# One phase in place of two: the first layer norm joined with the scatter pass of a two-layer graph network

## The chip, the core and the metric

The kernel runs on one core of one Trainium2 chip. The metric is the device time of one execution in microseconds (us). The kernel before takes 3603.36 us, the median of three runs (3598.51 to 3614.43 us). Five engines work side by side: TensorE (PE in the rows), VectorE (DVE), ScalarE (ACT), GpSimd (POOL) and SyncE (SP, which issues DMA transfers and computes nothing). They meet only through semaphores.

## The reference

Two layers of message passing over the same 100,000 edges of 6,250 nodes with 128 features, each followed by a residual sum and a layer norm:

```python
edge_index = jnp.stack([src, dst]); edge_index_t = jnp.stack([src, dst], axis=1)
x = _layernorm(x + _L0_gnn_ref(x, edge_attr_16, W_node, W_edge, attn_vec, edge_index))   # attention, softmax per dst, elu
x = _layernorm(x + _L1_gnn_ref(x, edge_attr_128, edge_index_t))
# _L1_gnn_ref(r, e, a):
rij = r[a[:, 0]] * e                                   # rows of src, times the edge's features
rji = r[a[:, 1]] * e                                   # rows of dst, times the edge's features
out = segment_sum(rij, a[:, 1]) + segment_sum(rji, a[:, 0])
```

The edges come sorted by `dst`. So `r[dst]` and the sums into `dst` are local, while `r[src]` and the sums into `src` are not.

## The kernel before, in words

Nodes are padded to 49 blocks of 128 (`BLOCKS`), edges to 784 tiles of 128 (`TILES`). 16 tiles are a group (`G = 16`), so there are 49 groups (`GROUPS`). A group is worked on in four quarters (`QUADS`) of four tiles. Edges whose `dst` falls outside their tile's own block of nodes are done again in 48 further tiles, three more groups: `ALLG` is 52.

The phases run one after the other, and at the end of each a barrier stops all engines: `phase_order`, `phase_nodes`, `phase_attend` (the first layer's messages), `phase_norm1`, `phase_scatter`, `phase_collect`, `phase_norm2`. The change touches the fourth and the fifth.

`phase_norm1` (line 1319) takes the summed messages `m.acc` and `m.acc_odd`, divides by the softmax denominator (lines 1373 to 1376, VectorE), applies elu (1355 and 1357 on ScalarE, 1385 on VectorE), adds the node's own `x` (1387) and takes statistics (1390). This is done in seven steps of seven blocks. Then blocks are scaled in place: VectorE scales the first 24 (1404), ScalarE the other 25 (1362). The result `m.x1` lies where `acc_odd` lay, so rows call it `acc_odd`. SyncE loads `x` through a buffer of two steps (1342; the third load waits until step 0 has been added), and at the end writes both halves of `m.x1` to memory as `X1` (1344 and 1346; `x_rows` in the rows). Only the collect phase reads `X1`.

`phase_scatter` (line 1496) computes `x1[dst] * edge_attr` for every edge and writes it to memory at the edge's place in the order of `src`. For a group g:

- SyncE loads the edges' `dst` numbers, each repeated over all partitions (`dstR`, line 1476), and their features (`ea_s`, line 1478). Each has two buffers of a group.
- ScalarE puts the numbers of the nodes in a PSUM bank (1598) and copies the `src` numbers next to the rows, one copy per quarter (1609).
- VectorE compares the two into a one-hot matrix `OT` of 16 tiles (1654).
- TensorE multiplies `OT` with the blocks of `x1`, 8 matmul records per quarter, picking the blocks by a table read into registers (1682).
- VectorE multiplies a quarter's product with the features into `cross` (1659).
- GpSimd issues one indirect DMA per tile, 16 in a group (1583): 128 rows of 576 bytes go to the places that `idx` names, in `rows_by_src`.

`cross` has two buffers as well. A quarter of group g is overwritten only when the same quarter of group g-2 has landed in memory (`put_before`).

Before the first group, VectorE computes `idx` from `posn` (1617 to 1622, with numbers that GpSimd makes at 1572) and clears the unused columns of `cross` (1623). The places are also turned by seven matmuls against the identity (1631 on VectorE, 1672 on TensorE, 1592 on ScalarE) and written to memory (`places`, 1557); the three last groups read them back from there (1565). On TensorE, VectorE and ScalarE the groups 0 and 1 are written out, the groups 2 to 47 are a loop of the engine (`pairs`), and the last ones are written out again. SyncE's loads lie inside a branch (line 383) on whether the edges were sorted.

Of the kernel before, what the change touches and what calls it, by code (L numbers as in the profile page):

```python
# [31 lines left out]
P = 128  # L32
# [1286 lines left out]
def phase_norm1(nc, m):  # L1319
    with ExitStack() as ctx:  # L1320
        sb = lambda name, shape, dt=F32: ctx.enter_context(nc.sbuf_tensor(name, shape, dt))
        sem = lambda name: ctx.enter_context(nc.semaphore(name))
        S = NODE_STEP
        e, add = sb("e", [P, 2, S, FEAT]), sb("add", [P, 2, S, FEAT])
        rec = sb("rec", [P, S, HEADS])
        stats = sb("stats", [P, BLOCKS, 6])
        sums, gaps, shift, var, dev, low = (sb(n, [P, BLOCKS]) for n in ("sums", "gaps", "shift", "var", "dev", "low"))
        eps = sb("eps", [P, 1])
        x_in = [sem(f"x_in_n{k}") for k in range(2)]
        x_added, y_ready, e_ready, relu_done = (sem(n) for n in ("x_added", "y_ready", "e_ready", "relu_done"))  # L1330
        chain, var_ready, dev_ready, low_ready, by_dve, by_act = m.norm
        xv = m.x.rearrange("(b p) f -> p b f", p=P)
        X1v = m.X1.rearrange("(b p) f -> p b f", p=P)
        HALVES = BLOCKS // 2

        with nc.Block() as block:
            @block.sync
            def _(sp):
# [4 lines left out]
                sp.wait_ge(by_dve, HALVES)  # L1343
                sp.dma_start(X1v[:, 0:HALVES, :], m.x1[:, 0:HALVES, :]).then_inc(m.x1_out, 16)
                sp.wait_ge(by_act, BLOCKS - HALVES)
                sp.dma_start(X1v[:, HALVES:BLOCKS, :], m.x1[:, HALVES:BLOCKS, :]).then_inc(m.x1_out, 16)

            @block.scalar
            def _(act):
                for n in range(NODE_ITERS):  # L1350
                    k = n % 2
                    act.wait_ge(y_ready, n + 1)
                    if n >= 2:
                        act.wait_ge(x_added, n - 1)
                    nc.scalar.activation(e[:, k, :, :], m.x1[:, S * n:S * (n + 1), :], ACT.Relu, scale=-1.0).then_inc(relu_done, 1)
                    act.wait_ge(relu_done, n + 1)
                    nc.scalar.activation(e[:, k, :, :], e[:, k, :, :], ACT.Exp, scale=-1.0).then_inc(e_ready, 1)
                act.wait_ge(var_ready, 1)
                nc.scalar.activation(dev[:, :], var[:, :], ACT.Sqrt, bias=eps[:, 0:1]).then_inc(dev_ready, 1)
                act.wait_ge(low_ready, 1)  # L1360
                for b in range(HALVES, BLOCKS):
                    nc.scalar.activation(m.x1[:, b, :], m.x1[:, b, :], ACT.Identity, bias=low[:, b:b + 1], scale=dev[:, b:b + 1]).then_inc(by_act, 1)

            @block.vector
            def _(dve):
                v = nc.vector
                link = Chain(dve, chain)
                v.memset(eps[:, :], EPS_LN)

                def mean_of_messages(n):  # L1370

                    here = slice(S * n, S * (n + 1))
# [20 lines left out]
                for n in range(NODE_ITERS):  # L1393
                    mean_of_messages(n)
                    if n:
                        residual(n - 1)
# [551 lines left out]
```

## Time and profile before

| | |
|---|---|
| median of 3 runs | 3603.36 us (3598.51 to 3614.43) |
| the profiled execution, its own time | 3607.91 us |
| its span in the profile | 3606.0 us |
| busy share of the span: PE, DVE, ACT, POOL | 53%, 54%, 28%, 67% |
| mean granted TensorE clock | 0.674 |
| first norm | 1333.4 to 1392.1 us from the span's start |
| scatter | 1392.6 us to about 2485 us |

The profiled execution took 1.91 us more than its span, and 4.55 us more than the median. The busy shares are means over seven phases with different limits, so what a change in one phase is worth has to be read inside that phase. Times of rows are microseconds from the start of the span. In the part that matters here GpSimd issues transfers back to back, and the others wait.

### The profile page before, as it was taken

The page shows a single profiled execution, that of the slowest core. Times are in us where ns is not written, and L with a number is a line of the kernel's source. Part 1 is how long each engine was busy: PE and PEld are TensorE (multiplying, and loading weights), DVE is VectorE, ACT ScalarE, POOL GpSimd, SP SyncE. Part 2 cuts the span into 40 slices and gives each one's busy share as a digit, 9 for nine tenths or more (in the row PEclk, how much of TensorE's full clock was granted, in tenths as well). Part 3 has the DMA queues.
Part 4 walks back from the last instruction along what each step waited for, and adds up shares of the span by engine and source line. Part 5 has one row for each costly group of instructions (what it writes and reads, how often), then busy time and mean ns, then how long its engine had stood idle before and what let it go on. Part 6 is the DMA issues. An engine that isn't in the chain of part 4 may idle for free. (4 is left out here: it accounts for less than half of the span.)

```text
span 3606.0 us, 51751 instructions
## 1 busy us (share of the span) xinstructions
PE 1925.3 (53%) x9969; PEld 1767.9 (49%) x9970; DVE 1959.8 (54%) x4937; ACT 1021.7 (28%) x2896; POOL 2424.4 (67%) x2502
## 2 busy tenths in 40 slices
PE   4177777777777761433334333322555555565652
PEld 3176777677777651322323222222555545555552
DVE  3966676766666565222222222223666766666675
ACT  0144444444444442000000000001333333333341
POOL 0777776766666301777777777777777777777772
PEclk8567666766666665666655666665877777767776
DMA  3333333333333105666656566565666565665653
GB/s 91 70 70 71 69 66 64 68 66 64 66 65 61 40 23 144 176 168 154 168 155 163 162 156 169 159 126 147 161 166 161 155 172 151 169 159 151 175 135 86
DMA packets 693439, 436.55 MB, mean 121 GB/s; under 512 B 187156, under 2 KB 651310, under 8 KB 693166
## 3 DMA queue, kind: packets, MB, share of 16 engines
q1 hardware_dynamic: 610578, 258.30, 30.4%
q0 software_dynamic: 79872, 173.96, 17.9%
q8 instruction: 84, 1.38, 0.2%
q10 hardware_dynamic: 2716, 1.37, 0.1%
q14 instruction: 189, 1.55, 0.1%
HBM read 355.41 MB, written 77.99 MB: 120 GB/s over the span
## 5 line engine op out<-in xcount | busy, mean ns | idle before, releaser
L780 POOL DMA_INDIRECT ring<-h_rows,src_idx x784 | 759.0, 968 | 307.5 <-issue 231.8
L1583 POOL DMA_INDIRECT rows_by_src<-cross,idx_s x784 | 759.3, 968 | 266.1 <-issue 229.5
L1767 POOL DMA_INDIRECT got_rows<-x_rows,src_idx x784 | 765.6, 976 | 244.5 <-issue 235.9
L1682 PE MATMUL bank<-acc_odd,OT_s 128*128 x1664 | 373.2, 392 | 681.2 <-issue 611.2
L1682 PEld LDWEIGHTS bank<-acc_odd,OT_s 128*128 128x128 f32 x1664 | 321.6, 274 | 732.9 <-issue 726.4
L1860 PE MATMUL bank<-got_rows,O_c 128*128 128x128 f32 x1664 | 352.8, 379 | 491.2 <-DVE got_rows L1835 467.5
L1860 PEld LDWEIGHTS bank<-got_rows,O_c 128*128 128x128 f32 x1664 | 307.5, 277 | 532.1 <-DVE got_rows L1835 463.4
L1825 DVE TENSOR_TENSOR acc<-acc,bank 128x128 f32 x1664 | 463.6, 287 | 179.7 <-issue 118.4
L1659 DVE TENSOR_TENSOR cross<-ea_s,bank 128x512 f32<-128x512 f32 x208 | 143.0, 688 | 740.4 <-DMA rows_by_src<-cross,idx_s 696.7
L1779 ACT ACTIVATE OS_c<-const,nrel_c 128x128 f32<-128x128 f32 x832 | 263.3, 387 | 710.7 <-DVE nrel_c L1798 710.7
L1187 PEld LDWEIGHTS bank<-sdst,OT_b 128*128 128x128 f32 x1664 | 300.9, 267 | 187.7 <-issue 185.1
L1187 PE MATMUL bank<-sdst,OT_b 128*128 x1664 | 297.7, 305 | 168.6 <-ACT OT_b L822 166.3
L1205 PE MATMUL bank<-ring,O_b 128*128 128x136 f32 x1664 | 362.7, 380 | 43.3 <-DVE acc_odd L1116 34.1
L1205 PEld LDWEIGHTS bank<-ring,O_b 128*128 128x128 f32 x1664 | 313.5, 270 | 53.5 <-DVE acc L1116 37.9
L1860 PE MATMUL bank<-srow,OS_c 128*128 128x128 f32 x1664 | 307.9, 347 | 0.0
L1609 ACT COPY cross<-srcT 128x4 f32 (+1 forms) x196 | 38.0, 197 | 912.5 <-DMA rows_by_src<-cross,idx_s 912.5
L1116 DVE TENSOR_TENSOR acc<-acc,bank 128x136 f32 x416 | 123.3, 296 | 311.3 <-PE bank L1205 240.4
L1860 PEld LDWEIGHTS bank<-srow,OS_c 128*128 128x128 f32 x1664 | 291.9, 263 | 0.0
L822 ACT COPY OT_b<-bank 128x512 f32<-128x512 f32 x208 | 117.9, 587 | 549.6 <-PE bank L1171 542.2
L801 ACT ACTIVATE O_b<-const,nrel_b 128x128 f32<-128x128 f32 x832 | 263.5, 389 | 4.2 <-PE bank L1205 4.2
L1835 DVE TENSOR_TENSOR got_rows<-got_rows,ea_c 128x512 f32<-128x512 f32 x208 | 143.1, 688 | 165.2 <-DMA got_rows<-x_rows,src_idx 152.8
L1171 PE MATMUL bank<-const,O_b 128*128 128x128 f32 x832 | 178.2, 368 | 1.3 <-ACT O_b L805 1.3
(278 smaller groups left out, 2250.3 us busy)
## 6 DMA issues: line engine op xcount, KB each, us to landing
srow<-rows_by_src SPq DMA_DIRECT2D x98, 576.0 KB
dstR<-in_dst SPq DMA_DIRECT2D x98, 512.0 KB, 8.4
ea_s<-in_ea SPq DMA_DIRECT2D x98, 512.0 KB, 11.8
ea_c<-in_ea SPq DMA_DIRECT2D x98, 512.0 KB
ring<-h_rows,src_idx POOLq DMA_INDIRECT x784
rows_by_src<-cross,idx_s POOLq DMA_INDIRECT x784, 2.3
got_rows<-x_rows,src_idx POOLq DMA_INDIRECT x784
ef<-in_ea SPq DMA_DIRECT2D x49, 128.0 KB, 3.2
```

Of the source, the lines that this page charges most:

```text
L780: nc.gpsimd.indirect_dma_start(ring[:, x % RING, s, :], None, m.H, bass.IndirectOffsetOnAxis(ap=at, axis=0)).then_inc(rows_in[x % RING], 16)
L801: last = nc.scalar.activation(O[:, g % 2, s, :], iota, ACT.Abs, bias=nrel[:, G * g + s:G * g + s + 1])
L1171: last = nc.tensor.transpose(bank[q % 2][:, u * P:(u + 1) * P], O[:, b.a % 2, QUAD * q + u, :], ident)
L1187: last = nc.tensor.matmul(bank[2][:, s * W:(s + 1) * W], OT[:, q % 2, u, :], m.sdst[:, bass.ds(blocks[u], 1), 0:W].rearrange("p b h -> p ( ...
L1205: nc.tensor.matmul(slot(u), O[:, g % 2, s, :], ring[:, g % RING, s, :], start=True, stop=True).then_inc(agg_psum[u], 1)
L1583: nc.gpsimd.indirect_dma_start(m.S, bass.IndirectOffsetOnAxis(ap=at, axis=0), cross[:, k, s, :], None).then_inc(put[k][q], 16)
L1682: last = nc.tensor.matmul(bank[q][:, u * P:(u + 1) * P], OT[:, k, QUAD * q + u, :], m.x1[:, bass.ds(blocks[u], 1), :].rearrange("p b f -> ...
L1767: nc.gpsimd.indirect_dma_start(got_rows[:, k, s, :], None, m.X1, bass.IndirectOffsetOnAxis(ap=at, axis=0)).then_inc(got[k][q], 16)
L1779: last = nc.scalar.activation(OS[:, k, s, :], iota, ACT.Abs, bias=nrel[:, k, s:s + 1])
L1825: v.tensor_tensor(a, a, part[:, u * P:(u + 1) * P], ALU.add).then_inc(done, 1)
L1835: v.tensor_tensor(part, part, ea[:, k, QUAD * q:QUAD * (q + 1), :], ALU.mult).then_inc(fwd_ready, 1)
L1860: last = nc.tensor.matmul(bank[3 * side + n % 3][:, u * P:(u + 1) * P], one_hot[:, s, :], rows[:, s, 0:FEAT], start=True, stop=True)
```

## The change

The norm and the scatter become one phase without a barrier between them. Its parts:

- SyncE issues all seven loads of `x` at once, into a buffer of 49 blocks, behind them the branch and the loads of groups 0 and 1, then the two writes of `X1`, then group 2. The norm's first addition of `x` waits for all seven loads (`x_in`, 16 times 7).
- VectorE scales 27 blocks and ScalarE 22 (`SCALED`); the second norm's constants follow.
- `idx` and the clearing of `cross` go from VectorE to GpSimd, as nine instructions during the norm.
- The seven turns of the places stand behind groups 1 to 7 instead of ahead of group 0; their write follows SyncE's loads of group 8, and they are read back from group 10 on.
- ScalarE prepares groups 0 and 1 ahead of the norm.
- TensorE waits for ScalarE's 22 blocks, then takes group 0.
- The loops of TensorE, VectorE and ScalarE are written out.

On SyncE, at the border of the two phases (the rows of the branch's side for unsorted edges, `dst_ordered`, which stand first and are the same as the other side's). Before:

```order
L1342 DMA add<-in_x 128x7x128 x2
L1342 DMA add<-in_x 128x7x128 [waits x_added] x5
L1344 DMA x_rows<-acc_odd 128x24x128 [waits by_dve]
L1346 DMA x_rows<-acc_odd 128x25x128 [waits by_act]
L1336 UNCONDITIONAL_BRANCH
L1537 UNCONDITIONAL_BRANCH [waits barrier_Pool_Activation_PE_DVE_SP_release]
L382 TENSOR_LOAD unsorted
L382 ISA x2
L383 COMPARE_AND_BRANCH
L1476 DMA dstR<-dst_ordered 128x8x128 x2
L1478 DMA ea_s<-ea_ordered 128x8x128 x2
```

SyncE at the same place, now:

```order
L1490 DMA add<-in_x 128x7x128 x7
L382 TENSOR_LOAD unsorted
L382 ISA x2
L383 COMPARE_AND_BRANCH
L1388 DMA dstR<-dst_ordered 128x8x128 x2
L1390 DMA ea_s<-ea_ordered 128x8x128 x2
L1388 DMA dstR<-dst_ordered 128x8x128 x2
L1390 DMA ea_s<-ea_ordered 128x8x128 x2
L1474 DMA x_rows<-acc_odd 128x27x128 [waits by_dve]
L1476 DMA x_rows<-acc_odd 128x22x128 [waits by_act]
L1388 DMA dstR<-dst_ordered 128x8x128 [waits s_back]
L1388 DMA dstR<-dst_ordered 128x8x128
```

The loads of groups 0 and 1 have moved ahead of the writes of `X1`, and the barrier between them is gone.

On VectorE, from the end of the norm to the first product, before:

```order
L1613 UNCONDITIONAL_BRANCH [waits barrier_Pool_Activation_PE_DVE_SP_release]
L1617 CAST idx_s<-posn 128x784
L1618 TENSOR_TENSOR away<-dstT,baseB 128x784
L1619 TENSOR_SCALAR gone<-away 128x784 [waits s_link]
L1621 CAST aside_f<-aside 128x48 [waits aside_ready,s_link]
L1622 COPY_PREDICATED idx_s<-gone,aside 128x784
L1623 MEMSET cross 128x32x15
L1631 COPY turned_s<-posn 128x2x4x16
L1631 COPY turned_s<-posn 128x2x4x16 [waits pos_psum] x5
L1631 COPY turned_s<-posn 128x16 [waits pos_psum]
L1654 TENSOR_TENSOR OT_s<-dstR,bank 128x2048 [waits s_node,s_in0]
L1659 TENSOR_TENSOR cross<-ea_s,bank 128x4x128 [waits s_spread] x4
```

VectorE from the norm's scaling on, now:

```order
L1603 TENSOR_SCALAR acc_odd<-acc_odd,shift,dev 128x128 x27
L1626 TENSOR_TENSOR OT_s<-dstR,bank 128x2048 [waits s_node,s_in0]
L1631 TENSOR_TENSOR cross<-ea_s,bank 128x4x128 [waits s_spread] x4
L1626 TENSOR_TENSOR OT_s<-dstR,bank 128x2048 [waits s_node,s_in1]
L1631 TENSOR_TENSOR cross<-ea_s,bank 128x4x128 [waits s_spread] x4
L1641 COPY turned_s<-posn 128x2x4x16
L1626 TENSOR_TENSOR OT_s<-dstR,bank 128x2048 [waits s_spread,s_node,s_in0]
```

The comparison of group 0 follows the 27 scalings directly; the first turn comes behind group 1.

On GpSimd, ahead of the first indirect DMA, now (before, only the IOTA stood there):

```order
L1498 MEMSET cross 128x32x15
L1499 IOTA aside 128x800
L1501 TENSOR_TENSOR away<-dstT,baseB 128x784
L1502 ISA
L1502 TENSOR_SCALAR away<-away 128x784 [waits s_put_link]
L1503 TENSOR_TENSOR aside<-aside,posn 128x784 [waits s_put_link]
L1504 TENSOR_TENSOR away<-away,aside 128x784 [waits s_put_link]
L1505 TENSOR_TENSOR away<-away,posn 128x784 [waits s_put_link]
L1506 CAST idx_s<-away 128x784 [waits s_put_link]
L1507 TENSOR_TENSOR aside<-aside,posn 128x48 [waits s_put_link]
L1518 DMA rows_by_src<-cross,idx_s 104448x144 [waits s_col,s_back,s_put_link]
```

Seven of the nine read SBUF, and they run on an engine that stood still during the norm.

The diff, cut to its core:

```diff
-def phase_norm1(nc, m):
...
-                for n in range(NODE_ITERS):
-                    if n >= 2:
-                        sp.wait_ge(x_added, n - 1)
-                    sp.dma_start(add[:, n % 2, :, :], xv[:, S * n:S * (n + 1), :]).then_inc(x_in[n % 2], 16)
...
@@ phase_norm2
-        DVE1, ACT1 = BLOCKS // 2, BLOCKS - BLOCKS // 2
+        DVE1, ACT1 = m.scaled, BLOCKS - m.scaled
@@ phase_scatter
+        e, add = sb("e", [P, 2, S, FEAT]), sb("add", [P, BLOCKS, FEAT])
...
+        SCALED = m.scaled = 27
...
-        SPOTS_FROM = 4
+        SPOTS_FROM = 10
...
@@ sync
                         load(edges, g)
                         if g == 1:
+                            sp.wait_ge(by_dve, SCALED)
+                            sp.dma_start(X1v[:, 0:SCALED, :], m.x1[:, 0:SCALED, :]).then_inc(m.x1_out, 16)
+                            sp.wait_ge(by_act, BLOCKS - SCALED)
+                            sp.dma_start(X1v[:, SCALED:BLOCKS, :], m.x1[:, SCALED:BLOCKS, :]).then_inc(m.x1_out, 16)
+                        if g == SUPERS + 2:
                             sp.wait_ge(pos_ready, SUPERS + 1)
...
+                for n in range(NODE_ITERS):
+                    sp.dma_start(add[:, S * n:S * (n + 1), :], xv[:, S * n:S * (n + 1), :]).then_inc(x_in, 16)
@@ gpsimd
+                p.memset(cross[:, :, :, FEAT + 1:SW], 0.0)
+                p.iota(aside[:, :], pattern=[[0, TILES // ASIDE + 1], [P, ASIDE]], base=EDGES, channel_multiplier=1,
+                       allow_small_or_imprecise_dtypes=True)
+                link(p.tensor_tensor(away[:, :], m.dstT[:, :], m.baseB[:, 0:TILES], ALU.subtract))
+                link(p.tensor_scalar(away[:, :], away[:, :], P - 0.5, None, ALU.is_gt))
+                link(p.tensor_tensor(aside[:, 0:TILES], aside[:, 0:TILES], m.posn[:, :], ALU.subtract))
+                link(p.tensor_tensor(away[:, :], away[:, :], aside[:, 0:TILES], ALU.mult))
+                link(p.tensor_tensor(away[:, :], away[:, :], m.posn[:, :], ALU.add))
+                link(p.tensor_copy(idx[:, :], away[:, :]))
+                link(p.tensor_tensor(aside[:, G:G + RES], aside[:, G:G + RES], m.posn[:, G:G + RES], ALU.add))
@@ scalar
+                for g in range(2):
+                    lanes(g)
+                    columns(g)
...
+                for b in range(SCALED, BLOCKS):
+                    nc.scalar.activation(m.x1[:, b, :], m.x1[:, b, :], ACT.Identity, bias=low[:, b:b + 1], scale=dev[:, b:b + 1]).then_inc(by_act, 1)
+                for g in range(2, ALLG):
+                    lanes(g)
+                    columns(g)
+                    if g - 2 <= SUPERS:
+                        act.wait_ge(pos_psum, g - 1)
+                        nc.scalar.copy(posT[0:WIDTH(g - 2), g - 2, :], bank[4][0:WIDTH(g - 2), 0:P]).then_inc(pos_ready, 1)
@@ vector (norm, in residual)
+                    dve.wait_ge(x_in, 16 * NODE_ITERS)
+                    v.scalar_tensor_tensor(here, here, -1.0, add[:, S * n:S * (n + 1), :], ALU.add, ALU.add).then_inc(x_added, 1)
@@ vector (groups, behind a group's products)
+                    if 1 <= g <= SUPERS + 1:
+                        d = g - 1
...
+                        v.tensor_copy(into, places).then_inc(pos_turned, 1)
@@ tensor
+                pe.wait_ge(by_act, BLOCKS - SCALED)
+                for g in range(ALLG):
+                    k = g % 2
                     pe.wait_ge(OT_ready, g + 1)
...
+                    if 1 <= g <= SUPERS + 1:
+                        w = WIDTH(g - 1)
+                        pe.wait_ge(pos_turned, g)
+                        if g > 1:
+                            pe.wait_ge(pos_ready, g - 1)
+                        nc.tensor.transpose(bank[4][0:w, 0:P], turned[:, 0:w], ident).then_inc(pos_psum, 1)
```

`SUPERS` is 6, `lanes(g)` is the node numbers of a group (before: line 1598), `columns(g)` its four copies of `src` numbers (before: line 1609).

## Rows read from the trace of the kernel before

**Rows 1.** Waits of POOL (us in total, times, longest us).

```profile
POOL rows_by_src L1583 <- issue: 242.6, 796, 0.3
POOL rows_by_src L1583 <- DVE cross L1659: 28.7, 5, 27.4
POOL rows_by_src L1583 <- ACT cross L1609: 8.5, 28, 0.3
```

**Rows 2.** Instructions on `cross`: duration ns min/median/max, first and last start, then DMA landing.

```profile
L1583 POOL DMA_INDIRECT rows_by_src<-cross,idx_s x784: 965/969/999, 1420.9 to 2417.9; - x196
L1583 POOL DMA_INDIRECT rows_by_src<-cross,ridx_s x48: 965/969/972, 2419.2 to 2479.0; - x48
...
DMA to landing us min/median/max: 2.3/2.3/13.0
```

**Rows 3.** Timeline at the border (start us, us, engine, line, [idle before <-releaser]).

```profile
1391.65 0.47 SPq L1346 DMA_DIRECT2D x_rows<-acc_odd  x1
1392.55 0.87 POOL L1572 IOTA aside<- 128x800 uint32 x1 [163.80 <-POOLq L1336]
1392.56 1.28 DVE L1617 CAST idx_s<-posn 128x784 uint32<-128x784 f32 x1 [4.55 <-PEq L1336]
...
1394.76 0.57 DVE L1619 TENSOR_SCALAR gone<-away 128x784 int32<-128x784 f32 x1
...
1397.66 0.28 DVE L1631 COPY turned_s<-posn 128x128 f32<-128x128 f32 x1 [0.56 <-PE bank L1672]
...
1399.62 1.04 SPq L1476 DMA_DIRECT2D dstR<-in_dst  x2
...
1414.04 2.29 DVE L1654 TENSOR_TENSOR OT_s<-dstR,bank 128x2048 f32<-128x2048 int32 x1 [11.73 <-DMA ea_s<-in_ea]
...
1417.21 5.76 PE L1682 MATMUL bank<-acc_odd,OT_s 128*128 x24 [14.30 <-DVE OT_s L1654]
...
1420.86 1.00 POOL L1583 DMA_INDIRECT rows_by_src<-cross,idx_s  x1 [27.44 <-DVE cross L1659]
```

**Rows 4.** Timeline of the norm: its start, first addition of `x`, scaling.

```profile
1333.36 34.93 SPq L1342 DMA_DIRECT2D add<-in_x  x7
...
1333.44 1.15 DVE L1373 TENSOR_TENSOR acc<-acc,acc_odd 128x952 f32<-128x952 f32 x1
...
1340.51 1.09 DVE L1387 SCALAR_TENSOR_TENSOR acc_odd<-acc_odd,add 128x896 f32<-128x896 f32 x1
...
1381.77 6.24 DVE L1404 TENSOR_SCALAR acc_odd<-acc_odd,shift,dev 128x128 f32<-128x128 f32 x24
1381.89 9.73 ACT L1362 ACTIVATE acc_odd<-acc_odd,low,dev 128x128 f32<-128x128 f32 x25 [0.78 <-DVE low L1401]
1388.04 0.37 SPq L1344 DMA_DIRECT2D x_rows<-acc_odd  x1
```

**Rows 5.** DMA issues, 1330 to 1420 us: count, KB each, median us to landing.

```profile
add<-in_x SPq DMA_DIRECT2D x7, 448.0 KB, 3.9
...
x_rows<-acc_odd SPq DMA_DIRECT2D x1, 1600.0 KB, 10.0
x_rows<-acc_odd SPq DMA_DIRECT2D x1, 1536.0 KB, 7.0
```

**Rows 6.** A stretch with loads of `x` (its length, busy us by engine, clock, DMA share, GB/s).

```profile
1335.00:1337.00 2.00, 0.00 (x0) 0.00 (x0) 1.97 (x3) 0.47 (x1) 0.00 (x0) 0.50 1.00 290
```

**Rows 7.** Timeline at the start of the collect phase.

```profile
2485.34 3.42 DVE L1789 COPY acc<-acc_odd 128x6272 f32<-128x6272 f32 x1
2485.78 3.83 POOL L1767 DMA_INDIRECT got_rows<-x_rows,src_idx  x1 [5.84 <-POOLq L1536]
```

**Rows 8.** Timeline of group 2's load, comparison and first product.

```profile
1425.38 1.01 SPq L1476 DMA_DIRECT2D dstR<-in_dst  x2
...
1442.18 2.29 DVE L1654 TENSOR_TENSOR OT_s<-dstR,bank 128x2048 f32<-128x2048 int32 x1 [5.74 <-DMA ea_s<-in_ea]
...
1447.76 0.69 DVE L1659 TENSOR_TENSOR cross<-ea_s,bank 128x512 f32<-128x512 f32 x1 [3.30 <-PE bank L1682]
```

More of the change, by code:

```diff
@@ L1588, in _, with lanes @@
             @block.scalar
             def _(act):
-                for d in range(SUPERS + 1):
-                    act.wait_ge(pos_psum, d + 1)
-                    nc.scalar.copy(posT[0:WIDTH(d), d, :], bank[4][0:WIDTH(d), 0:P]).then_inc(pos_ready, 1)
-                def work(i, k):
-                    g = 2 * i + k
-                    if late(g):
+                def lanes(g):
+                    if g >= 2:
                         act.wait_ge(OT_ready, g - 1)
-                    nc.scalar.activation(node_bank[k], m.baseB[:, bass.ds(G * g, G)], ACT.Identity, bias=m.lane[:, 0:1]).then_inc(node_ready, 1)
-                    residual = isinstance(g, int) and g >= GROUPS
-                    if residual:
-                        act.wait_ge(res_ready, 1)
+                    nc.scalar.activation(node_bank[g % 2], m.baseB[:, G * g:G * (g + 1)], ACT.Identity, bias=m.lane[:, 0:1]).then_inc(node_ready, 1)
@@ new lines, in _ @@
+                for n in range(NODE_ITERS):
+                    k = n % 2
+                    act.wait_ge(y_ready, n + 1)
+                    if n >= 2:
+                        act.wait_ge(x_added, n - 1)
+                    nc.scalar.activation(e[:, k, :, :], m.x1[:, S * n:S * (n + 1), :], ACT.Relu, scale=-1.0).then_inc(relu_done, 1)
+                    act.wait_ge(relu_done, n + 1)
+                    nc.scalar.activation(e[:, k, :, :], e[:, k, :, :], ACT.Exp, scale=-1.0).then_inc(e_ready, 1)
@@ new lines, in residual @@
+                def residual(n):
+                    here = m.x1[:, S * n:S * (n + 1), :]
+                    dve.wait_ge(e_ready, n + 1)
+                    dve.wait_ge(y_ready, n + 1)
+                    link(v.scalar_tensor_tensor(here, here, 0.0, e[:, n % 2, :, :], ALU.max, ALU.add))
+                    dve.wait_ge(x_in, 16 * NODE_ITERS)
+                    v.scalar_tensor_tensor(here, here, -1.0, add[:, S * n:S * (n + 1), :], ALU.add, ALU.add).then_inc(x_added, 1)
+                    dve.wait_ge(x_added, n + 1)
+                    for b in range(S * n, S * (n + 1)):
+                        last = v.bn_stats(stats[:, b, :], m.x1[:, b, :])
+                    return last
@@ new lines, in _ @@
+                for n in range(NODE_ITERS):
+                    mean_of_messages(n)
+                    if n:
+                        residual(n - 1)
+                link(residual(NODE_ITERS - 1))
+                spread_of(v, link, stats, sums, gaps, shift, var).then_inc(var_ready, 1)
+                dve.wait_ge(dev_ready, 1)
+                link(v.reciprocal(dev[:, :], dev[:, :]))
+                v.tensor_tensor(low[:, :], shift[:, :], dev[:, :], ALU.mult).then_inc(low_ready, 1)
+                m.norm_links = link.n
```

195 lines of the change are left out of this document (59 added, 136 removed).

## The prediction, written before the changed kernel was run

> **What bounds the kernel now.** I read the page's busy shares first, then the waits of GpSimd, then the timeline around the border of the two phases. The page's shares alone would mislead: no engine is above 67%. Inside the scatter the waits of GpSimd say more: 242.6 us in 796 pieces of at most 0.3 us are its own issuing, and what it waited for others is 28.7 us on VectorE, of which 27.4 us are one wait, plus 8.5 us in 28 pieces of 0.3 us, which are the same issuing gap under another name [rows 1]. So GpSimd is never late after its first issue. The 784 issues start between 1420.9 and 2417.9 us, which is 997.0 / 783 = 1.273 us each, and with the 48 of the last groups it goes on to 2479.0 us at the same pace [rows 2]. The scatter is a row of 832 issues at 1.273 us, and only what stands before its first one, at 1420.86 us, can be saved inside it.
>
> What stands before it: the norm's last event on SyncE starts at 1391.65, the barrier lets the engines go at 1392.55, SyncE issues its first load of group 0 only at 1399.62, and VectorE's comparison waits 11.73 us for it until 1414.04. TensorE starts at 1417.21 and GpSimd at 1420.86 [rows 3]. VectorE's work on `idx` and on the turns lies inside that wait for the load, so it is not on the path.
>
> **The change part by part.** I count in the times of the profiled execution and ask when GpSimd's first scatter issue comes.
>
> *The path with the loads out of it.* VectorE's scaling starts at 1381.77; 24 blocks take 6.24 us, 0.26 us each, so 27 take 7.02 us, to 1388.79. ScalarE's 25 blocks take 9.73 us from 1381.89, 0.389 us each, so 22 take 8.56 us, to 1390.45 [rows 4]. The comparison of group 0 follows on VectorE: 2.29 us, to 1391.08. That is later than ScalarE's end, so TensorE's new wait for ScalarE's blocks costs nothing, with 0.63 us to spare. If ScalarE were later by more than that, the path would be later by the rest. From the comparison's end to TensorE's first matmul are 1417.21 - 1416.33 = 0.88 us, and from there to GpSimd's first issue 1420.86 - 1417.21 = 3.65 us [rows 3]. The first issue would come at 1391.08 + 0.88 + 3.65 = 1395.61, a gain of 1420.86 - 1395.61 = 25.25 us, if the norm itself stayed where it is. It does not.
>
> *Are group 0's loads there by then?* The seven loads of `x`, 7 x 448 KB = 3136 KB, and then the branch and two groups of 2 MB stand ahead. Before, SyncE needed from 1392.55 to 1399.62, 7.1 us, for the branch, and group 0 took from 1399.62 to 1414.04, 14.4 us [rows 3]. Added to the end of the loads of `x` worked out next (1347), even two groups one after the other end at 1347 + 7.1 + 2 x 14.4 = 1383, ahead of 1388.8. Hidden, by 5.8 us for both and 20 us for group 0.
>
> *The wait for all of x.* Before, VectorE's first addition of `x` starts at 1340.51 without any wait, 7.15 us after the first load was issued [rows 4]; one load lands in 3.9 us [rows 5]. Now it needs all 3136 KB. The two writes of `X1` move exactly that many bytes (1600 + 1536 KB): issued at 1388.04 and 1391.65, the second landed 10.0 us after its issue, so 1401.65 - 1388.04 = 13.6 us in all [rows 3 to 5]. By the rate with loads of `x` in flight, 290 GB/s [rows 6], 3.21 MB take 11.1 us, and what one load has on top of its 1.6 us of transfer is 2.3 us: 13.4 us. So all of `x` is there at 1333.36 + 13.4 = 1346.8, and VectorE stands still for 6.3 us. Behind the waiting instruction stands the rest of the norm on VectorE, for which ScalarE and then the whole scatter wait. In the norm VectorE has no gap to give back, so all 6.3 us reach the path. Bounds: 3 us, if the loads overlap better than these rows, and 9 us, if they come at a third less than 290 GB/s.
>
> *Nine instructions on GpSimd during the norm.* The trace shows that these two engines can stop each other. GpSimd's IOTA starts at 1392.55 and ends at 1393.42; VectorE's CAST of 784 elements, started at 1392.56, takes 1.28 us, where a one-input pass of the same length takes 0.57 us two rows later [rows 3]. At the start of the collect phase the reverse stands: an indirect DMA issue takes 3.83 us instead of 0.97 while VectorE copies for 3.42 us [rows 2, 7]. In both, the one behind was held until the one ahead had ended. Whether VectorE's additions and products of two inputs, most of the norm, are held too by a GpSimd instruction that reads SBUF, no row shows. I cost both. If not: 0. If so: a pass over 800 elements on GpSimd took 0.87 us [rows 3]; two-input passes may take longer, on VectorE 0.96 against 0.57 us. At least 6 x 0.87 us and 1.5 us for the three small or non-reading ones are 6.7 us; with the two-input four at 1.7 times and 0.3 us between instructions it is 12 us. VectorE's own work up to the wait for `x` is 7.07 us from 1333.44. Done strictly by turns, the two are through at 1347.2 or at 1352.5. The wait for `x` until 1346.8 covers the first case, and in the second at most 5.7 us are left over. I take 1.7 us, nearer to the lower end, since GpSimd runs freely while VectorE waits for `x`.
>
> The Trainium skill says the same against this change ("SBUF — State Buffer", "SBUF: two separate sides"): the port pair that VectorE and GpSimd share is an exclusive lock held for a whole instruction, and a VectorE operation with two SBUF inputs is in it against a GpSimd operation that reads SBUF. By its "GPSIMD Engine Reference", "3.1 Elementwise — side-by-side cycle accounting", a two-input pass of 2048 elements takes 4.5 us on GpSimd, an estimate of 1.7 us for 784; by that the sum comes near the upper case and the time is 3 to 4 us later than my forecast. No row here shows either.
>
> *Turns between groups 1 to 7.* VectorE's copy is 0.28 us each [rows 3], 2.0 us in all, and may hold GpSimd that long, as the collect row shows for a copy: between 0 and 2.0 us, I take 0.5, since GpSimd holds nothing in its 0.3 us gaps and a copy that starts inside an issue waits itself. TensorE and ScalarE do the rest in time in which they wait for transfers. The write of the places now waits on SyncE for ScalarE's seventh copy; behind it stand the loads of group 9. They come one group later than before, 20.4 us. GpSimd has 40.7 us of issues (groups 7 and 8) between the last issue of group 6 and its need for group 9. Of these go up to 13.0 us for landing [rows 2], some 17 us for the load (group 2's took 1442.18 - 1425.38 = 16.8) and 1447.76 + 0.69 - 1442.18 = 6.3 us for comparison, matmuls and product [rows 8]: 36 us, and the places' own write goes ahead of the loads. With everything at its worst that is about level; with the median landing of 2.3 us some 10 us are to spare. Cost 0.
>
> *Writes of X1 at the start of the scatter.* They now share the first 14 us with GpSimd's issues, and group 2's load stands behind them. Before, group 2 was ready at 1448.5 and needed at 1420.86 + 32 x 1.273 = 1461.6, 13.1 us of cover [rows 3, 8]. The writes, 13.6 us from about 10 us before the first issue, can take some 6 us of it. Cost 0.
>
> *The rest.* Loops written out, `idx` off VectorE, groups 0 and 1 prepared ahead on ScalarE, the shares of 27 and 22: all beside GpSimd's row of issues or in waits. The second norm is not changed but for two constants. The end of the scatter and the collect phase follow GpSimd and move with it.
>
> **Sum.** 25.25 - 6.3 - 1.7 - 0.5 = 16.75 us. Against the profiled execution's own time: 3607.91 - 16.75 = 3591.2 us. Its time lies 4.55 us above the median of the runs, so for the median: 3603.36 - 16.75 = 3586.6, 3587 us.
>
> **The rivals.**
> - *VectorE is not held at all.* The norm shifts by 6 us only and the gain is 19 us: 3584 us. For it: most of GpSimd's work fits into VectorE's wait for `x`. Against: the two rows in which one engine held the other.
> - *GpSimd's passes are long and hold the norm.* Beyond the wait another 6 to 8 us: gain 10 us, 3593 us. For it: rows 3 and 7. Against: GpSimd's pass over 800 elements, 0.87 us.
> - *A hole opens in GpSimd's row of issues*, at group 2 (behind the writes of `X1`) or at group 9 (behind the late write of the places). At group 2 some 7 us of cover are left, at group 9 none at the worst; if group 9 comes 7 us late, they are lost: 3594 us.
> - *Slower than before.* The same lock, with GpSimd's elementwise passes far slower than its IOTA. The gain is gone when the norm shifts by 25 us, and it is slower beyond 0.5% when it shifts by 43 us. That needs 36 us past the wait for `x`, or some 7 us for each of the six long passes, eight times the IOTA. I know no row for GpSimd's arithmetic, so it stays: 3622 us.
>
> **How the numbers follow.** Forecast 0.50, not held 0.20, long passes 0.15, hole 0.09, slower 0.06. A measurement of this kernel can tell about 0.5%, 18 us, from no change, and my 16.75 us stand just inside. With some 4 us of doubt in the sum and in the medians, the forecast's half gives 0.20 beyond the bound, the unheld case 0.15, the others nearly none: faster 0.37, same 0.57, slower 0.06. The range goes from 3577 (nothing held, the wait for `x` at its 3 us, a median 4 us lower) to 3600 (long passes and a hole together).
>
> **What would show it.** GpSimd's first scatter issue near 1404 us instead of 1420.9, and the last 1.273 x 831 later, with no wait beyond 0.3 us between. One wait of VectorE for `x` of about 6 us in the norm. VectorE's two-input rows in the norm longer than 1.09 and 1.13 us only where GpSimd works. The comparison of group 0 right behind the 27th scaling. The forecast is wrong if the wait for `x` is above 9 us, if GpSimd's nine instructions last beyond 20 us, or if GpSimd waits at group 2 or 9.

## The result and the profile after

The changed kernel takes 3569.99 us, the median of seven runs (3566.22 to 3582.51). The kernel before, timed beside it, takes 3599.31 us (3587.18 to 3614.43, seven runs). The ratio is 0.9927, with a 95% interval of 0.9901 to 0.9953: some 26 us faster. The forecast was 3587 us with a range from 3577 to 3600. **The time lies below the range, so the prediction was wrong.** Timed again later, the changed kernel took 3577.18 us (3572.53 to 3580.45, six runs) against 3598.8 us, ratio 0.994 (0.992 to 0.9959). By these runs the gain is 22 us and the median lies at the lower end of the range; by the others it is 26 us.

I cut both profiled executions at four events: the start of the norm (VectorE's first row, the MEMSET of `eps`, 0.08 us after SyncE's first load of `x`), VectorE's `low` ahead of the scaling, GpSimd's first scatter issue and its last. This cut is used for every run below. The events are read to 0.1 us, so a difference can be off by 0.1 us.

| us | before | after | difference |
|---|---|---|---|
| start of the norm | 1333.4 | 1332.4 | -1.0 |
| norm start to `low` | 48.2 | 55.2 | +7.0 |
| `low` to first scatter issue | 39.3 | 14.8 | -24.5 |
| first to last scatter issue | 1058.1 | 1049.1 | -9.0 |
| last issue to the end | 1127.0 | 1126.7 | -0.3 |
| span | 3606.0 | 3578.2 | -27.8 |

The two rows between the start of the norm and the first issue are together -17.5 us, where 17.25 us were forecast. The 9.0 us in the row of issues were not forecast at all. The start of the norm varies between 1318 and 1335 us over the executions of all kernels here. Even the changed kernel alone has it at 1332.4 us here and at 1322.9 us in its second profile (`changed_again`), where GpSimd waited 79.6 us for TensorE in the phase ahead instead of 87.5. The source of that phase is not changed, and the cut leaves its scatter out.

GpSimd's waits in the changed kernel (us in total, times, longest us):

```profile
POOL rows_by_src L1518 <- issue: 302.3, 813, 54.7
...
POOL rows_by_src L1518 <- ACT cross L1538: 4.3, 14, 0.3
POOL rows_by_src L1518 <- DMA rows_by_src<-cross,ridx_s: 0.9, 3, 0.3
POOL rows_by_src L1518 <- DVE cross L1631: 0.6, 2, 0.3
```

The 54.7 us lie ahead of the first issue. All other waits are 0.3 us or less, as in [rows 1]: no hole has opened. The issues themselves (duration ns min/median/max, first and last start us), to be read against [rows 2]:

```profile
L1518 POOL DMA_INDIRECT rows_by_src<-cross,idx_s x784: 954/958/1092, 1402.4 to 2391.0; - x196
L1518 POOL DMA_INDIRECT rows_by_src<-cross,ridx_s x48: 954/958/962, 2392.2 to 2451.5; - x48
```

Every issue is 11 ns shorter: 958 ns where it was 969. From start to start that is (2391.0 - 1402.4) / 783 = 1.2626 us where it was 1.2733. Over 831 intervals these 10.7 ns are 8.9 us. The gap between issues is still 0.30 us.

The timeline of the changed kernel at the start of the norm and around the first issue (start us, us):

```profile
1332.33 8.01 SPq L1490 DMA_DIRECT2D add<-in_x  x7
...
1333.68 1.83 POOL L1501 TENSOR_TENSOR away<-dstT,baseB 128x784 f32<-128x784 f32 x1
...
1334.38 2.08 DVE L1575 TENSOR_TENSOR acc_odd<-acc,rec 128x896 f32<-128x896 f32 x1
1335.60 2.90 POOL L1502 TENSOR_SCALAR away<-away 128x784 f32<-128x784 f32 x1
1336.38 1.77 DVE L1572 TENSOR_TENSOR acc<-acc,acc_odd 128x952 f32<-128x952 f32 x1
...
1338.58 1.84 POOL L1503 TENSOR_TENSOR aside<-aside,posn 128x784 f32<-128x784 f32 x1
1338.97 2.40 DVE L1575 TENSOR_TENSOR acc_odd<-acc,rec 128x896 f32<-128x896 f32 x1
1340.50 2.57 POOL L1504 TENSOR_TENSOR away<-away,aside 128x784 f32<-128x784 f32 x1
1341.29 2.73 DVE L1584 SCALAR_TENSOR_TENSOR acc_odd<-acc_odd,e 128x896 f32<-128x896 f32 x1
...
1343.15 2.56 POOL L1505 TENSOR_TENSOR away<-away,posn 128x784 f32<-128x784 f32 x1
1345.78 0.84 POOL L1506 CAST idx_s<-away 128x784 uint32<-128x784 f32 x1
1345.81 1.75 DVE L1586 SCALAR_TENSOR_TENSOR acc_odd<-acc_odd,add 128x896 f32<-128x896 f32 x1 [1.79 <-DMA add<-in_x]
...
1387.73 7.01 DVE L1603 TENSOR_SCALAR acc_odd<-acc_odd,shift,dev 128x128 f32<-128x128 f32 x27
1387.85 8.57 ACT L1555 ACTIVATE acc_odd<-acc_odd,low,dev 128x128 f32<-128x128 f32 x22 [0.78 <-DVE low L1600]
1394.64 2.29 DVE L1626 TENSOR_TENSOR OT_s<-dstR,bank 128x2048 f32<-128x2048 int32 x1
...
1398.71 2.07 PE L1656 MATMUL bank<-acc_odd,OT_s 128*128 x8 [67.68 <-issue]
...
1402.37 1.09 POOL L1518 DMA_INDIRECT rows_by_src<-cross,idx_s  x1 [54.66 <-issue]
```

The same rows of VectorE in the kernel before:

```profile
1335.41 1.09 DVE L1376 TENSOR_TENSOR acc_odd<-acc,rec 128x896 f32<-128x896 f32 x1
1336.42 1.14 DVE L1373 TENSOR_TENSOR acc<-acc,acc_odd 128x952 f32<-128x952 f32 x1
...
1339.39 1.08 DVE L1385 SCALAR_TENSOR_TENSOR acc_odd<-acc_odd,e 128x896 f32<-128x896 f32 x1
```

Two costs show here. VectorE's addition of `x` starts at 1345.81, which is 13.5 us after the first load was issued, but VectorE is idle for only 1.79 us of that. Its other rows have become long instead: 2.08, 2.40 and 2.73 us where they were 1.08 or 1.09 us. Each ends 0.95 us after a GpSimd pass that had started ahead of it: the pass at 1333.68 ends at 1335.51 and VectorE's row at 1336.46, and so again at 1340.42 and 1341.37, at 1343.07 and 1344.02. So in these three VectorE's work fits the time after the pass is over. GpSimd is held in the same way: its 2.57 us from 1340.50 are 1.70 us from the end of VectorE's row at 1341.37. One row does not fit a strict turn: VectorE's 1.77 us from 1336.38 (1.14 before) end at 1338.15, while GpSimd's comparison runs on until 1338.50. Why is open.

### The profile page after: what moved, and what is told of

Read it like the earlier page. It is cut to its first block and busy times, and to the rows that moved or that the text cites. A ratio compares the mean times of both kernels' runs of the same rounds, so it can differ in the third digit from the quotient of the medians.

```text
span 3578.2 us, 50864 instructions
## 1 busy us (share of the span) xinstructions
PE 1908.7 (53%) x9969; PEld 1769.4 (49%) x9969; DVE 1961.0 (55%) x4934; ACT 1016.7 (28%) x2893; POOL 2430.0 (68%) x2510
## 5 line engine op out<-in xcount | busy, mean ns | idle before, releaser
L1518 POOL DMA_INDIRECT rows_by_src<-cross,idx_s x784 | 750.8, 958 | 293.5 <-issue 288.6
L1656 PE MATMUL bank<-acc_odd,OT_s 128*128 x1664 | 364.7, 396 | 694.3 <-DVE OT_s L1626 548.1
L1838 PE MATMUL bank<-got_rows,O_c 128*128 128x128 f32 x1664 | 344.7, 372 | 498.2 <-DVE got_rows L1813 483.8
L1838 PEld LDWEIGHTS bank<-got_rows,O_c 128*128 128x128 f32 x1664 | 299.9, 270 | 535.8 <-DVE got_rows L1813 477.3
L1538 ACT COPY cross<-srcT 128x4 f32<-128x4 f32 x196 | 38.0, 197 | 913.2 <-DMA rows_by_src<-cross,idx_s 913.2
```

Of the source, the lines that this page charges most:

```text
L1518: p.indirect_dma_start(m.S, bass.IndirectOffsetOnAxis(ap=at, axis=0), cross[:, k, s, :], None).then_inc(put[k][q], 16)
L1656: last = nc.tensor.matmul(bank[q][:, u * P:(u + 1) * P], OT[:, k, QUAD * q + u, :], m.x1[:, bass.ds(blocks[u], 1), :].rearrange("p b f -> ...
L1838: last = nc.tensor.matmul(bank[3 * side + n % 3][:, u * P:(u + 1) * P], one_hot[:, s, :], rows[:, s, 0:FEAT], start=True, stop=True)
```

## The experiments

Two questions were open: what shortens the issues, and how the 7.0 us of the norm divide. Each table row is one profiled execution, cut as above ("head" is from the start of the norm to the first issue). Kernels named `b_` are the kernel before with one edit, those named `a_` the changed kernel with one edit.

| kernel | norm to `low` | head | ns from issue to issue | row of issues |
|---|---|---|---|---|
| before | 48.2 | 87.5 | 1273.3 | 1058.1 |
| after | 55.2 | 70.0 | 1262.6 | 1049.1 |
| b_idx_moved | 48.2 | 87.3 | 1273.3 | 1058.1 |
| a_idx_padded | 54.5 | 69.1 | 1262.6 | 1049.2 |
| a_loops | 55.1 | 69.9 | 1262.6 | 1049.2 |
| b_pool_passes | 48.2 | 87.3 | 1262.6 | 1049.2 |
| b_pool_memsets | 48.2 | 87.1 | 1273.9 | 1058.6 |
| b_pool_one_small | 48.2 | 87.5 | 1273.3 | 1058.1 |
| b_pool_small_cast | 48.2 | 87.0 | 1273.4 | 1058.2 |
| b_pool_long_add | 48.2 | 87.3 | 1273.3 | 1058.1 |
| b_pool_small_cmp | 48.2 | 87.2 | 1262.8 | 1049.4 |
| b_cmp_then_iota | 48.2 | 87.0 | 1262.5 | 1049.2 |
| a_x_each | 54.3 | 69.0 | 1262.8 | 1049.4 |
| a_idx_dve | 54.5 | 69.3 | 1273.7 | 1058.5 |
| a_best | 48.2 | 62.9 | 1273.2 | 1058.0 |
| a_best_cmp | 48.2 | 62.9 | 1262.6 | 1049.2 |

The distance from issue to issue has two values, 1273 and 1263 ns, and nothing between (1273.2 to 1273.9 and 1262.5 to 1262.8), on each of the chips used. So one execution is enough to read it.

### Is it where `idx` lies, or the loops?

```diff
# b_idx_moved: idx and ridx at the addresses of the changed kernel
-        gone, away = sb("gone", [P, TILES], I32), sb("away", [P, TILES])
+        away = sb("away", [P, TILES])
...
+        gone, aside_f = sb("gone", [P, TILES], I32), sb("aside_f", [P, RES])
# a_idx_padded: the changed kernel, with idx where it was before
-        away, aside = sb("away", [P, TILES]), ...
+        pad, away, aside = sb("pad", [P, TILES + RES]), sb("away", [P, TILES]), ...
# a_loops: groups 10 to 47 as a loop again on TensorE, VectorE and ScalarE
+            with engine.Fori(LOOPED // 2, GROUPS // 2) as i:
```

> The kernel before, with the tiles `gone` and `aside_f` allocated behind `idx_s` and `ridx_s`, so that the two index tiles lie 3328 bytes lower in SBUF, where the changed kernel has them. Nothing else moves on any engine. In the changed kernel GpSimd's scatter issues take 958 ns (median) and start every 1.263 us; before, 969 ns and 1.273 us. Theory A (the place of the index tiles sets it): 958 ns here, the scatter 9 us shorter, span about 3597. Theory B (GpSimd's own elementwise passes ahead of the issues) and theory C (the loops of the other engines) both expect 969 ns and the time of before.

> The changed kernel with a pad of 3328 bytes ahead of `away`, so that `idx_s` and `ridx_s` lie where the kernel before has them (the norm's tiles move up as well). Theory A: 969 ns, 9 us slower than the changed kernel. Theories B and C: 958 ns and no change.

> The changed kernel with TensorE, VectorE and ScalarE in loops again for the groups 10 to 47. Theory C (written-out code of the other engines makes GpSimd's issues shorter): 969 ns within the loops and 958 outside them, 7 us slower. Theories A and B: 958 ns throughout, and the time of the changed kernel within 3 us.

Measured: 969 ns with `idx` moved in the kernel before, 958 ns with it moved back in the changed one, 958 ns with the loops back. The address of `idx` and the loops are both out as causes. The profiled times were 3606.93 us (the kernel before, timed beside it: 3603.83), 3565.26 us and 3583.28 us. The last two differ by 18 us, of which 12.8 us are the start of the norm (1318.5 and 1331.3 us): one execution's time tells less here than its cut.

### Is it what GpSimd did before?

```diff
# b_pool_passes, behind the IOTA of the kernel before; results unused
+                link(nc.gpsimd.tensor_tensor(trial[:, :], m.dstT[:, :], m.baseB[:, 0:TILES], ALU.subtract))
+                link(nc.gpsimd.tensor_scalar(trial[:, :], trial[:, :], P - 0.5, None, ALU.is_gt))
+                link(nc.gpsimd.tensor_copy(trial_i[:, :], trial[:, :]))
# b_pool_memsets: three memsets of `trial` in their place
# b_pool_one_small: one addition of a single column in their place
```

> The kernel before, with three elementwise passes of 784 elements on GpSimd (a subtraction, a comparison, a cast) behind its IOTA, ahead of the first scatter issue, into scratch tiles behind the index tiles. They lie in GpSimd's wait for the first product and are not on the path. Theory B: 958 ns per issue in the scatter, 9 us faster. Theories A and C: 969 ns, no change.

> The kernel before, with three memsets of 784 elements on GpSimd where the run with three passes had a subtraction, a comparison and a cast: as many instructions, nothing read, no arithmetic. Theory B1 (arithmetic passes leave GpSimd's cores in a state in which a scatter issue is 11 ns shorter): 969 ns per issue, as before. Theory B2 (it is only how many instructions stand ahead on GpSimd): 958 ns.

> The kernel before, with one addition of a single column on GpSimd behind its IOTA. If any arithmetic pass does it (B1 in its simple form): 958 ns per issue and a row of issues 9 us shorter, 1049.2 instead of 1058.1 us from the first to the last. If it takes the comparison, the cast, or long passes: 969 ns and 1058.1 us. B2 with one more instruction: either.

The three passes alone, in the old kernel with its two phases and its barrier, bring the shorter issue. The operations on `cross` there (duration ns min/median/max, first and last start us):

```profile
L1588 POOL DMA_INDIRECT rows_by_src<-cross,idx_s x784: 954/958/1087, 1407.2 to 2395.8; - x196
```

Three memsets do not:

```profile
L1588 POOL DMA_INDIRECT rows_by_src<-cross,idx_s x784: 965/969/1013, 1414.7 to 2412.2; - x196
```

Nor does the addition of one column. So neither the number of instructions ahead of the issues nor arithmetic on GpSimd as such is the cause. Then each of the three passes was tried by itself:

```diff
# b_pool_small_cmp: a comparison of one column
+                link(nc.gpsimd.tensor_scalar(m.spare[:, 0:1], m.spare[:, 1:2], P - 0.5, None, ALU.is_gt))
# b_pool_small_cast: a cast of one column
+                link(nc.gpsimd.tensor_copy(spare_i[:, :], m.spare[:, 1:2]))
# b_pool_long_add: only the subtraction, all 784 columns
+                link(nc.gpsimd.tensor_tensor(trial[:, :], m.dstT[:, :], m.baseB[:, 0:TILES], ALU.subtract))
# b_cmp_then_iota: the comparison of one column, ahead of the IOTA
```

> The kernel before with a single comparison against a constant (is_gt), one column wide, on GpSimd behind its IOTA. The three-pass run had an addition, a comparison and a cast; one small addition alone changed nothing. The comparison differs from both others in that another instruction that the program does not name stands ahead of it in GpSimd's stream. Theory B-cmp (the comparison does it): 958 ns per scatter issue, row of issues 1049.2 us. Theories B-cast, B-long: 969 ns and 1058.1 us.

> The kernel before with a single cast to uint32, one column wide, on GpSimd behind its IOTA. Theory B-cast (the cast does it): 958 ns and a row of 1049.2 us. Theories B-cmp, B-long: 969 ns and 1058.1 us.

> The kernel before with one subtraction of 784 columns on GpSimd behind its IOTA, without the comparison and the cast of the three-pass run. Theory B-long (it takes a long pass, of whatever kind): 958 ns and 1049.2 us. Theories B-cmp, B-cast: 969 ns and 1058.1 us.

> The kernel before with the one-column comparison on GpSimd ahead of its IOTA instead of behind it. If the comparison (or the unnamed instruction ahead of it) sets GpSimd up for all that follows: 958 ns per issue still, row 1049.3 us. If it must be the last thing that GpSimd ran before the issues: 969 ns, 1058.1 us.

One comparison of one column does it. The costliest groups of `b_pool_small_cmp`, its row (busy us, mean ns):

```profile
L1574 POOL TENSOR_SCALAR spare<-spare 128x1 f32<-128x1 f32 x1 | 0.4, 432 | 0.1
```

and the issues behind it in the same kernel:

```profile
L1585 POOL DMA_INDIRECT rows_by_src<-cross,idx_s x784: 954/958/1072, 1422.5 to 2411.3; - x196
```

With the IOTA between the comparison and the issues it is the same, 954/958 ns, so it isn't the last instruction ahead of them that counts. The cast and the long subtraction leave 965/969 ns. In GpSimd's order of instructions an unnamed one, shown as ISA, stands right ahead of the comparison. Whether that one or the comparison itself sets the pace was not tried apart, and why either should is open.

The gathers of the other phases tell more. In `b_pool_passes`, ahead of the scatter and behind it, both are at 944 ns, as in the kernel before:

```profile
L780 POOL DMA_INDIRECT ring<-h_rows,src_idx x784: 938/944/1748, 90.6 to 1144.1; - x196
...
L1772 POOL DMA_INDIRECT got_rows<-x_rows,src_idx x784: 940/944/3837, 2463.2 to 3468.2; - x196
```

In `b_pool_one_small`, which adds only the addition of one column, the scatter stays at 969 ns but both gathers are slower, 952 and 955 ns:

```profile
L780 POOL DMA_INDIRECT ring<-h_rows,src_idx x784: 947/952/1936, 92.3 to 1140.0; - x196
...
L1769 POOL DMA_INDIRECT got_rows<-x_rows,src_idx x784: 951/955/3830, 2472.5 to 3487.5; - x196
```

`b_pool_small_cast` and `b_pool_long_add` have the same 952 and 955 ns. All other kernels, those with the comparison among them, have 944 or 945 ns in both. The last issue in the first of these rows starts at 1140.0 us, and the added addition runs only at 1380.0 us. So an instruction added to GpSimd's program can change issues that ran ahead of it. For the scatter this means: the kernels that hold the comparison (with the unnamed instruction) have the shorter issue, but that it comes from having run the comparison is not shown. `b_cmp_then_iota` doesn't tell the two apart either. How the instructions in GpSimd's program set these paces is open.

### How do the 7 us of the norm divide?

```diff
# a_x_each: each load of x has its own semaphore
-                    sp.dma_start(add[...], xv[...]).then_inc(x_in, 16)
+                    sp.dma_start(add[...], xv[...]).then_inc(x_each[n], 16)
...
-                    dve.wait_ge(x_in, 16 * NODE_ITERS)
+                    dve.wait_ge(x_each[n], 16)
# a_idx_dve: GpSimd keeps only its MEMSET and IOTA; idx is made on VectorE
# between the comparison of group 0 and its first product
+                    if g == 0:
+                        link(v.tensor_copy(idx[:, :], m.posn[:, :]))
+                        link(v.tensor_tensor(away[:, :], m.dstT[:, :], m.baseB[:, 0:TILES], ALU.subtract))
+                        link(v.tensor_scalar(gone[:, :], away[:, :], P - 0.5, None, ALU.is_gt))
...
+                        v.copy_predicated(idx[:, :], gone[:, :], aside[:, 0:TILES]).then_inc(link_sem, 1)
# a_best: both of these edits
```

> The changed kernel with a semaphore for each of the seven loads of x, so that step n of the norm waits for its own load. In the changed kernel the norm from its start to the end of its sums (the row of `low`) takes 55.2 us against 48.2 before, 7.0 us more: I read 5.2 us as VectorE held by GpSimd's passes and 1.8 us as the wait for x. Theory L (the hold is real and the wait is only what is left over): 53.4 us, 1.8 us less. Theory W (the wait for x is the whole price, and the stretched VectorE rows only fill it): 48.2 to 49 us, since VectorE would then meet the passes without losing time.

> The changed kernel with the index arithmetic back on VectorE, placed between group 0's comparison and its first product, in VectorE's wait for TensorE (3.3 us of work in a wait of 3.9 us); GpSimd keeps the memset and the IOTA. The wait for all of x stays. Theory L: no VectorE row of the norm above 1.13 us, one wait for x of 6.2 us in place of 1.8, sums done 54.4 us after the norm's start instead of 55.2. Theory B1: with GpSimd's arithmetic gone an issue takes 969 ns again, and the row of issues is 9 us longer, so the kernel is some 8 to 9 us slower than the changed one. If B1 is wrong: 958 ns and about 1 us faster.

> The changed kernel with both: a semaphore for each load of x, and the index arithmetic on VectorE behind group 0's comparison (GpSimd has its memset and IOTA only). Theory L (hold and wait are the only two prices of the norm, each covering part of the other): sums of the norm done 48.2 us after its start as in the kernel before, first scatter issue 63 us after it (70.0 in the changed kernel), no wait of VectorE for x. With GpSimd's arithmetic gone its issues take 969 ns again: the row of issues 1058 us. So against the changed kernel 7 us gained and 9 us lost, about 2 us slower. Theory W would have the head at 69 us still.

`a_x_each` has no wait for `x`, and still 6.1 us of the norm's shift are left (54.3 - 48.2). They are the stretched rows alone. Neither expected value came, 53.4 us or 48.2 to 49 us: taking out a wait of 1.8 us gave back 0.9 us. Its timeline shows the hold moved onto the very instruction that had waited:

```profile
1337.37 2.57 POOL L1506 TENSOR_TENSOR away<-away,posn 128x784 f32<-128x784 f32 x1
1338.27 2.61 DVE L1587 SCALAR_TENSOR_TENSOR acc_odd<-acc_odd,add 128x896 f32<-128x896 f32 x1
1340.00 1.58 POOL L1507 CAST idx_s<-away 128x784 uint32<-128x784 f32 x1
```

`a_idx_dve` has no stretched row, and its wait for `x` has the full length that was forecast (waits of VectorE: us, times, longest):

```profile
DVE acc_odd L1579 <- DMA add<-in_x: 6.3, 1, 6.3
```

Its shift is 54.5 - 48.2 = 6.3 us. Either cost alone is worth 6 us, and both together 7.0 us: they cover each other. Taking one away gives back 1 us or less. `a_best` takes both away, and its norm is as long as before (48.2 us). Its timeline at the start of the norm shows VectorE's rows whole again, beside a MEMSET and an IOTA on GpSimd, and the addition of `x` without a wait:

```profile
1318.12 7.96 SPq L1492 DMA_DIRECT2D add<-in_x  x7
1318.13 0.50 POOL L1499 MEMSET cross<- 128x480 f32 x1 [101.93 <-POOLq L717]
...
1318.20 1.15 DVE L1566 TENSOR_TENSOR acc<-acc,acc_odd 128x952 f32<-128x952 f32 x1
1318.58 0.87 POOL L1500 IOTA aside<- 128x800 uint32 x1
...
1320.17 1.09 DVE L1569 TENSOR_TENSOR acc_odd<-acc,rec 128x896 f32<-128x896 f32 x1
...
1324.15 1.08 DVE L1578 SCALAR_TENSOR_TENSOR acc_odd<-acc_odd,e 128x896 f32<-128x896 f32 x1
...
1325.27 1.09 DVE L1580 SCALAR_TENSOR_TENSOR acc_odd<-acc_odd,add 128x896 f32<-128x896 f32 x1
```

But `a_best` has no comparison on GpSimd, and its issues are back at 969 ns. It gains 7.1 us in the head and loses 8.9 us in the row.

### Both together

```diff
# a_best_cmp: a_best, and behind GpSimd's IOTA
+                p.tensor_scalar(m.spare[:, 0:1], m.spare[:, 1:2], P - 0.5, None, ALU.is_gt).then_inc(put_link, 1)
```

> The changed kernel with a semaphore for each load of x, the index arithmetic on VectorE behind group 0's comparison, and on GpSimd one comparison of a single column behind its IOTA, on scratch. If hold, wait and the comparison are the three prices found so far: sums of the norm done 48.2 us after its start, first scatter issue after 63 us (70.0 in the changed kernel, 87.4 before), 958 ns per issue and a row of 1049.3 us. So 24.5 + 9 = 33.5 us faster than the kernel before, ratio 0.9907, and 7 us faster than the changed kernel. If the comparison only works ahead of a norm or scatter in their old form: 1058 us for the row and ratio 0.993.

> The changed kernel as it is, in the same rounds, as the yardstick: ratio to the kernel before 0.9927 as measured first (within 0.990 to 0.995), head 70.0 us, row of issues 1049.2 us.

`a_best_cmp` has the short head (62.9 us) and the short issues:

```profile
L1513 POOL DMA_INDIRECT rows_by_src<-cross,idx_s x784: 954/958/1072, 1382.6 to 2371.2; - x196
```

In the same five rounds it takes 3564.85 us (3557.9 to 3573.34), ratio to the kernel before 0.9909 (0.9886 to 0.9931), and the changed kernel 3577.18 us, ratio 0.994 (0.992 to 0.9959). The upper end of the one, 0.9931, lies above the lower end of the other, 0.992, so the intervals overlap a little. By the cut's head it should be 7.1 us faster than the changed kernel (70.0 - 62.9); the medians say 12 us, and their scatter of 8 to 15 us covers the rest. By its cut and its median it is the fastest version that was run; the overlap of the intervals leaves the last word open.

## Why the prediction was wrong

**The step that failed** is the one that made everything after the first issue a constant: "The scatter is a row of 832 issues at 1.273 us", and under "The rest" that what else changes lies "all beside GpSimd's row of issues". The row went at 1.2626 us and was 9.0 us shorter, 0.25% of the kernel, with GpSimd never late. The cause lies in a part that was costed only for what it does to VectorE: among the nine instructions is a comparison, and `b_pool_small_cmp` shows that adding one such instruction of one column shortens all 832 issues. The range was worked out from waits and passes alone. It had no term for the pace of the issues, and so it was too high at its lower end: without these 9.0 us the measured 3570 us would be 3579 us, inside the range.

With the 9.0 us the sum would be 3586.6 - 9.0 = 3577.6 us. What is left to 3570 is mostly the median of the kernel before, 3603.36 us in its first three runs and 3599.31 us in seven. Against that one the cut gives 3599.31 - 17.5 - 9.0 = 3572.8 us.

That 17.5 us came out where 16.75 us were forecast is in part luck. The norm's shift was 1.0 us cheaper than forecast and the turns 0.5 us, while the path from `low` to the first issue gained some 0.8 us less, and these misses cancel.

**The path with the loads out: right but for one term.** The 27 scalings took 7.01 us (7.02 forecast), ScalarE's 22 blocks 8.57 us (8.56), the comparison 2.29 us and followed the last scaling at once. ScalarE ended at 1396.42, ahead of the comparison's end at 1396.93, so its wait is free, with 0.51 us to spare. TensorE started 1.78 us after the comparison instead of 0.88. That 0.9 us is a cost that was missed, also in `a_best` (its head of 62.9 us is 24.6 us shorter than before, not 25.25). What it is made of is open. From there to GpSimd's issue it was 3.66 us (3.65).

**The loads of groups 0 and 1: right.** The comparison waits for none of them.

**The wait for all of x: right in when, not in where it shows.** All of `x` was there 13.5 us after the first issue, with 13.4 us forecast from [rows 3 to 6]. "One wait of VectorE for `x` of about 6 us" was the sign to look for, and the trace has 1.8 us: the rest of that time went into held instructions. In `a_idx_dve`, where nothing holds VectorE, the wait is 6.3 us to the tenth.

**GpSimd's nine instructions: right in the mechanism, too dear by 1.0 us.** VectorE is held, two-input operations as well, which no row before had shown. The wait and the hold together cost 7.0 us, where 6.3 + 1.7 = 8.0 us were forecast: beyond the wait of 6.3 us the passes added 0.7 us and not 1.7. The nine instructions ended at 1347.71, 15.4 us after the norm's start. Five rows of VectorE, the first addition of `x` the last of them, are 5.2 us longer than they were, and 1.8 us of waiting are left. This is what the Trainium skill says ("SBUF — State Buffer", "SBUF: two separate sides"): VectorE with two SBUF inputs and GpSimd reading SBUF share a lock held for a whole instruction. The trace agrees in four of the five rows, which end 0.94 or 0.95 us after a pass that reads SBUF; the row at 1336.38 is stretched too but ends inside the pass. Beside the MEMSET and the IOTA of `a_best` the addition still takes 1.15 us. The estimate from "GPSIMD Engine Reference", "3.1 Elementwise — side-by-side cycle accounting", 1.7 us for a two-input pass of 784, agrees with 1.83 us for the first pass and with the 1.70 us that the fourth took once VectorE was through. The delay of 3 to 4 us that I had worked out from it did not come.

The rivals "not held at all" and "slower than before" fall with these rows. Of "long passes" the mechanism is there, but not the extra 6 to 8 us: the wait for `x` took most of it in.

**Turns between the groups: no cost.** With and without them the row of issues at either pace has the same length to 0.6 us (1049.1 to 1049.4 us, 1058.0 to 1058.6 us), and no wait exceeds 0.3 us. I had put down 0.5 us.

**The write of the places and group 9: right.** The timeline of SyncE's queue in the changed kernel:

```profile
1505.27 0.99 SPq L1388 DMA_DIRECT2D dstR<-in_dst  x2
1506.30 5.75 SPq L1390 DMA_DIRECT2D ea_s<-in_ea  x2
1545.34 0.38 SPq L1479 DMA_DIRECT2D places<-posT  x1
1545.76 0.54 SPq L1480 DMA_DIRECT2D places<-posT  x1
1546.35 1.39 SPq L1388 DMA_DIRECT2D dstR<-in_dst  x2
```

Group 9's load comes 41 us after group 8's, one group late, and nobody waits for it on GpSimd.

**The writes of X1: right.** They landed after 8.1 and 11.6 us, and no wait of GpSimd beyond 0.3 us followed at group 2. The rival of a hole falls for both places.

## What to carry to other kernels

Where one engine's row of equal instructions sets the length of a phase, the duration of one of them is a term of the sum, and it needs a doubt of its own in the range: 1% on 832 issues was a third of this change's gain. An instruction added in one phase can change the pace of another phase, even of an earlier one (944 to 952 ns here), so a profile of an edited kernel has to be read over its whole span. A wait and a hold that lie side by side cover each other, so taking one of them away tells nothing of the pair's price: 6.1 and 6.3 us alone were 7.0 us together, and 0 only when both were gone. To judge a change of half a per cent, cut the profile at events on both sides of it, since another phase may scatter by more than the change is worth (17 us here).

## What the hardware showed that I had not expected

- With one GpSimd comparison (TENSOR_SCALAR, even of 1 column, 0.43 us) added ahead of the scatter, each of its 832 indirect DMA issues takes 958 ns instead of 969, about 9 us in all. A one-column addition or cast, a subtraction over 784 columns and memsets don't do it.
- Adding only an addition, a cast or a subtraction makes the gathers of the other phases slower, 952 and 955 ns instead of 944, also those that run ahead of the added instruction.
- VectorE and GpSimd hold each other, in both directions: a held row ends 0.95 us after the pass ahead of it, three times to the hundredth of a microsecond. One stretched row ended inside a pass.
- At the border VectorE's one-input CAST was long beside the IOTA [rows 3] (1.28 us; 0.57 us in `a_best`, where it has no IOTA beside it), while the two-input addition beside an IOTA was not.
